# Feed-forward: norm statistics of 14 of 16 tiles in the stage in front, routing operations in pieces between the shared expert's products

**Profiler page.** The page is one execution under the profiler, slowest core; times in us unless marked ns, Lnnn a source line. Parts: engine busy times, 40 slices in busy tenths (PEclk is TensorE's granted clock), DMA queues, the critical chain, the costliest instruction groups (busy, mean ns, idle before and its releaser), DMA issues.

```text
span 2038.2 us, 37418 instructions
## 1 busy us (share of the span) xinstructions
PE 1744.0 (86%) x10964; PEld 1459.0 (72%) x10964; DVE 1310.9 (64%) x3843; ACT 918.5 (45%) x3071; POOL 918.0 (45%) x2063
## 2 busy tenths in 40 slices
PE   3778787999556999999998999999999997779990
PEld 2556566877445888887887887888888886668670
DVE  4676764322496888887887877878888863352222
ACT  2665662133334555545555455455555542211330
POOL 1544450600546654673574564466556544105006
PEclk9998986999777999999999999999999998869995
DMA  9200000223310111111111111211211121302224
GB/s 326 119 0 0 0 1 1 92 71 107 92 28 13 29 43 42 36 30 42 35 37 47 27 43 37 43 35 29 53 25 40 43 48 26 131 3 104 81 94 129
DMA packets 153895, 111.11 MB, mean 55 GB/s; under 512 B 109808, under 2 KB 139632, under 8 KB 152944
## 3 DMA queue, kind: packets, MB, share of 16 engines
q1 hardware_dynamic: 147568, 92.14, 16.2%
q0 software_dynamic: 6144, 16.79, 2.5%
HBM read 79.78 MB, written 34.21 MB: 56 GB/s over the span
## 4 chain that ended last, share of the span: by engine, by line
PE 73%; DVE 11%; issue 5%; POOL 4%; ACT 3%; DMA 2%; SPq 1%; DVEq 0%; POOLq 0%; ACTq 0%
PE bank L1218 10%; PE bank L1675 5%; PE bank L1384 5%; PE bank L905 5%; PE bank L849 4%; PE bank L928 3%; PE bank L1599 3%; PE bank L1431 3%; PE bank L1316 3%; PE bank L1556 3%; PE bank L1453 2%; PE bank L876 2%; PE bank L445 2%; PE bank L428 2%; POOL arena L1061 2%
## 5 line engine op out<-in xcount | busy, mean ns | idle before, releaser
L1242 DVE SCALAR_TENSOR_TENSOR arena<-bank,convw,arena 128x255 f32<-128x255 f32 (+2 forms) x768 | 327.9, 475 | 19.2 <-ACT arena L1232 10.2
L1218 PE MATMUL bank<-xT,big 128*128 128x256 f32 x1024 | 251.4, 391 | 5.3 <-DVE small L1352 2.9
L1502 POOL TENSOR_TENSOR arena<-arena 128x126 f32<-128x126 f32 (+22 forms) x496 | 177.2, 357 | 132.1 <-DMA arena<-in_eye 96.8
L1218 PEld LDWEIGHTS bank<-xT,big 128*128 128x128 f32 x1024 | 194.5, 197 | 31.1 <-DVE small L1352 3.7
L1504 POOL TENSOR_TENSOR arena<-arena 128x126 f32<-128x126 f32 (+22 forms) x496 | 184.5, 372 | 38.8
L680 POOL TENSOR_TENSOR arena<-arena,rsums 128x512 f32<-128x512 f32 x128 | 130.0, 1039 | 144.5 <-DVE rsums L540 144.5
L1232 ACT ACTIVATE arena<-bank,convw 128x256 f32<-128x256 f32 x256 | 105.6, 468 | 183.2 <-PE bank L1218 183.1
L1648 POOL TENSOR_TENSOR arena<-arena,small 128x1024 f32<-128x1024 f32 x32 | 60.7, 1898 | 277.5 <-DVE small L1640 276.5
L1061 POOL DMA_INDIRECT arena<-ys_rows,posi x64 | 61.7, 963 | 256.2 <-DMA ys_rows<-arena 237.3
L621 ACT ACTIVATE arena<-bank,negmax 128x256 f32<-128x256 f32 x256 | 118.4, 476 | 75.8 <-DVE negmax L534 74.5
L1384 PE MATMUL bank<-big,xT 128*128 128x256 f32 x512 | 127.4, 392 | 0.0
(11 more groups left out here) (285 smaller groups left out, 4382.7 us busy)
## 6 DMA issues: line engine op xcount, KB each, us to landing
wout<-in_wout SPq DMA_DIRECT2D x32, 512.0 KB, 4.2
arena<-xs_rows SPq DMA_DIRECT2D x26, 384.0 KB, 3.5
ys_rows<-arena SPq DMA_DIRECT2D x78, 128.0 KB, 1.7
arena<-u_blocks SPq DMA_DIRECT2D x32, 256.0 KB, 4.1
xs_rows<-in_zero SPq DMA_DIRECT2D x1, 4992.0 KB, 36.0
arena<-in_wde SPq DMA_DIRECT2D x2, 2048.0 KB, 17.2
big<-in_wqkv SPq DMA_DIRECT2D x1, 4096.0 KB, 17.6
u_blocks<-arena SPq DMA_DIRECT2D x128, 32.0 KB, 1.6
```

The lines of the kernel that those rows point to most:

```text
L1218: ins = nc.tensor.matmul(b[:, j, :], wqkv[:, k, w0 + j * P:w0 + (j + 1) * P], xT2[:, par, k, :], start=(k == 0), stop=(k == KD - 1))
L1242: ins = nc.vector.scalar_tensor_tensor(y[:, j, back:], b[:, j, 0:T - back], convw[:, 2 * p + s, 2 * e + j, TAPS - 1 - back:TAPS - back], y ...
L1502: psteps.link(nc.gpsimd.tensor_tensor(t, Yb[:, 0:nt, k:k + 1].to_broadcast([P, nt, w]), Ub[:, k, k + 1:].unsqueeze(1).to_broadcast([P, nt, ...
```

**Timings so far.**

| | us |
|---|---|
| median of 3 runs | 2042.89 |
| the profiled execution | 2040.02 |
| its span | 2038.2 |
| busy: PE / DVE / ACT / POOL | 1744.0 / 1310.9 / 918.5 / 918.0 |
| first feed-forward: last attention sum on x, first shared product, first slot transpose | 320.39, 351.31, 419.57 |
| second feed-forward: last delta sum on x, first shared product, first slot transpose | 1789.32, 1820.35, 1887.87 |

**Computes.**

```python
xf = layernorm(x)                                   # per token, over 256 features
probs = softmax(xf @ gate_w.T)                      # 8 experts
weights, indices = top_k(probs, 2); weights /= weights.sum()
out = sum over the two chosen e: weights_e * ((silu(xf @ w_gate[e]) * (xf @ w_up[e])) @ w_down[e])
sh = (silu(xf @ shw_gate) * (xf @ shw_up)) @ shw_down      # the shared expert, 352 wide
x = x + out + sigmoid(xf @ shgate_w) * sh
```

**Change tried.** The statistics of tiles 0 to 13 are taken by early_stats_dve: for the first feed-forward inside the last attention batch, behind its head groups 0 (6 tiles), 1 (6) and 3 (2); for the second inside the last rounds of the delta layer (5 tiles, 5 tiles, and 4 ahead of the last sum on x). stats_dve takes the last two tiles. For this st6 is carved from another stretch of memory. In the layer, choose_dve is cut into choose_dve, choose_second_dve and count_dve, place_dve into place_dve and expert_dve, with one of the shared expert's products between each two. count_pe stands at unit 4 where it stood at unit 2, and mix_act behind unit 4 where it stood behind unit 1.

```diff
--- before.py
+++ after.py
@@ -164,7 +164,7 @@
         ys_shared = carve(4 * D)
         ys = view(ys_shared, "p (a n) -> p a n", a=4)
         sact, shid = (view(ys_shared[:, 2 * T * c:2 * T * c + 2 * T], "p (a n) -> p a n", a=2) for c in range(2))
-        st6 = view(carve(NTILE * 6), "p (i n) -> p i n", i=NTILE)
+        st6 = view(carve(NTILE * 6, "small"), "p (i n) -> p i n", i=NTILE)
         mu, var, dmu, rs, nmr, m1, m2, mw = (view(carve(NTILE), "p (i n) -> p i n", n=1) for c in range(8))
         lg = view(carve(NTILE * 16), "p (i n) -> p i n", i=NTILE)
         eq, oh1, oh2, l2 = (view(carve(NTILE * E), "p (i n) -> p i n", i=NTILE) for c in range(4))
@@ -577,6 +577,8 @@
                 sums_dve(dve, a, G, 2)
                 if G == 1:
                     v_dve(dve, a, 1)
+                if prev and prep is None and G != 2:
+                    early_stats_dve(dve, 0, *{0: (0, 6), 1: (6, 12), 3: (12, 14)}[G])
                 if G == 0 and prep is not None:
                     prep_stats(dve, steps, prep)
                     prep_rsqrt(steps)
@@ -704,9 +706,15 @@
             return bank(b)[:, 0:KD * P].rearrange("p (k n) -> p k n", k=KD)
         LOADS = NSLOT // 3
 
+        def early_stats_dve(dve, rep, lo, hi):
+
+            dve.wait_ge(x_done, 2 * NBATCH * rep + (hi + 1) // 2)
+            for i in range(lo, hi):
+                nc.vector.bn_stats(st6[:, i, :], x[:, i, :])
+
         def stats_dve(dve, steps, rep):
 
-            for i in range(NTILE):
+            for i in range(NTILE - TT, NTILE):
                 ins = nc.vector.bn_stats(st6[:, i, :], x[:, i, :])
             steps.link(ins)
             nc.vector.tensor_tensor(mu, st6[:, :, 1:2], st6[:, :, 4:5], ALU.add)
@@ -783,8 +791,14 @@
             steps.link(nc.vector.tensor_copy(lg[:, :, 0:E + 1], rt[:, :, 0:E + 1]))
             l8 = lg[:, :, 0:E]
             first_max(steps, m1, l8, oh1)
-            steps.link(nc.vector.scalar_tensor_tensor(l2, oh1, -1e30, l8, ALU.mult, ALU.add))
+
+        def choose_second_dve(dve, steps):
+
+            steps.link(nc.vector.scalar_tensor_tensor(l2, oh1, -1e30, lg[:, :, 0:E], ALU.mult, ALU.add))
             first_max(steps, m2, l2, oh2)
+
+        def count_dve(dve, steps):
+
             steps.link(nc.vector.tensor_tensor(cnt[0][:, E:, :], oh1, oh2, ALU.add))
             for s in range(4):
                 a, b = cnt[s % 2], cnt[1 - s % 2]
@@ -818,6 +832,9 @@
             nc.vector.tensor_reduce(pos[:, 0, :], oh1, AX.X, ALU.add)
             steps.link(nc.vector.tensor_reduce(pos[:, 1, :], oh2, AX.X, ALU.add))
             nc.vector.tensor_scalar(posi[:, :, :], pos, -1.0, None, ALU.add).then_inc(pos_done, 1)
+
+        def expert_dve(dve, steps, rep):
+
             nc.vector.tensor_tensor(first, first, nt, ALU.add).then_inc(last_done, 1)
             dve.wait_ge(last_done, rep + 1)
             steps.link(nc.vector.tensor_tensor(c408, iota.unsqueeze(2).to_broadcast([P, 40, E]),
@@ -979,7 +996,7 @@
             units = 3 * NBATCH
             for u in range(units):
                 shared_up_pe(pe, rep, u, wsgu)
-                if u == 2:
+                if u == 4:
                     count_pe(pe, rep)
                 if u >= 2:
                     shared_down_pe(pe, rep, u - 2, wds)
@@ -1011,13 +1028,18 @@
                     turned_dve(dve, rep, b - 2)
             turned_dve(dve, rep, NBATCH - 1)
             choose_dve(dve, steps, rep)
-            for u in range(2):
+            shared_mul_dve(dve, rep, 0)
+            choose_second_dve(dve, steps)
+            shared_mul_dve(dve, rep, 1)
+            count_dve(dve, steps)
+            shared_mul_dve(dve, rep, 2)
+            place_dve(dve, steps, rep)
+            shared_mul_dve(dve, rep, 3)
+            expert_dve(dve, steps, rep)
+            mix_dve(dve, rep)
+            for u in range(4, 3 * NBATCH):
                 shared_mul_dve(dve, rep, u)
-            place_dve(dve, steps, rep)
-            mix_dve(dve, rep)
-            for u in range(2, 3 * NBATCH):
-                shared_mul_dve(dve, rep, u)
-                if u % 3 == 2 and u > 2:
+                if u % 3 == 2:
                     shared_x_dve(dve, rep, u // 3 - 1)
             shared_x_dve(dve, rep, NBATCH - 1)
             for s in range(NSLOT + 1):
@@ -1035,7 +1057,7 @@
             turned_act(act, rep, NBATCH - 2)
             for u in range(3 * NBATCH):
                 shared_act(act, rep, u)
-                if u == 1:
+                if u == 4:
                     mix_act(act, rep)
             for s in range(-1, NSLOT + 3):
                 if s + 1 < NSLOT:
@@ -1964,6 +1986,8 @@
                 if kind == "first":
                     for b in COMBINED[p]:
                         combine_dve(dve, steps, 0, b)
+                if kind == "tail" and p in (1, 2):
+                    early_stats_dve(dve, 1, 5 * p - 5, 5 * p)
 
         def gdn_act(act, g, par, kind):
             for p in range(PAIRS):
@@ -2024,6 +2048,7 @@
             steps.turn(base + STEPS_GDN * (NBATCH - 4))
             for g, kind in CLOSE:
                 gdn_dve(dve, steps, g, g % 2, kind)
+            early_stats_dve(dve, 1, 10, 14)
             add_x_dve(dve, NBATCH - 1)
 
         def gdn_all_act(act):
```

**Outcome.** The kernel needs nearly the same time, 0.49% less.

| | before | after |
|---|---|---|
| median us (10 runs each) | 2041.16 | 2028.54 |
| ratio after / before, 95% interval | | 0.9951 (0.9933 to 0.9969) |
| span of the profiled execution | 2038.2 | 2028.6 |
| idle of TensorE before the first transposes, first / second layer | 11.03 / 11.13 | 6.46 / 6.57 |

By the ratio the change saves 10.0 us of 2041, with an interval of 6.3 to 13.7. The forecast was 6.2. The timeline of the kernel after, start of the first feed-forward, answers to the earlier trace rows: columns are start, duration, engine, line, operation and, in brackets, the idle time before it and what ended it.

What follows compares the result with a forecast made beforehand. VectorE alone was taken to set the pace at each feed-forward's start, with TensorE idle 11.03 us. 2042.89 - 9.2 + 1.5 + 0.3 + 1.2 gave 2036.7 us, 0.3% less, between 2030.5 and 2042.0.

Steps and rivals of the forecast that it cites:

- Fourteen statistics out of the serial stretch, 9.2 us: Start of each feed-forward, TensorE idle: removing fourteen statistics of 0.329 us saves 4.6 us per layer, 9.2 us in both.
- 1.5 us given back in the last attention batch: Groups 0 and 1 each get six statistics, delaying the maxima that feed the exponentials by up to 1.3 us each.
- 0.3 us given back at the end of the delta layer: Five statistics, 1.6 us, mostly fit into VectorE's waits for TensorE, such as one of 5.27 us; 0.3 us comes back.
- 1.2 us given back by the split of the routing: Shared expert: unit 3's product, behind the placing operations, holds TensorE's down product 0.6 us longer, 1.2 us in both layers.
- The scatters stay hidden: Against the shared expert, scatters start about 5 us later, but the slots' load went at 405.03, slots began at 419.57.
- The split of the routing removes almost nothing from the path: Shared expert: splitting the routing saves almost nothing, since TensorE waited only 0.18 us at the third down product.

**Why the prediction was right in direction and missed a term.**

The main cause of the measured 10.0 us is the shorter serial stretch ahead of each feed-forward, 9.1 us. A second saving, 5.6 us in the two traces, lies in rounds of the delta layer into which the change puts nothing. Against both stand 2.5 us that come back at places that the traces show, and perhaps 2 more at the end of the delta layer. The terms that were forecast came to 6.2 us, and the same terms measured come to 6.6 us, but two of them missed in opposite directions (1.5 us given back was 0.1, 1.2 us was 2.1), so that this sum came out close by luck.

- **Fourteen statistics out of the serial stretch, 9.2 us: right.** TensorE's wait fell from 11.03 to 6.46 us in the first layer and from 11.13 to 6.57 us in the second. With all statistics taken three times it grew from 10.99 to 21.44 us and the stretches behind it kept their lengths within 0.2 us.
- **1.5 us given back in the last attention batch: wrong, it is 0.06 us.** At full clock the batch took 36.92 us with the early statistics added and 36.86 us without them. The maxima of two groups did come 0.5 us later each (289.10 - 282.20 = 6.90 us from one group's maxima to the next, against 6.41 us), but later groups wait for TensorE anyway and caught up. Idle time just before an operation was taken for all its slack; the slack sits also in the waits behind it.
- **0.3 us given back at the end of the delta layer: right at one place, not settled for the stretch.** In the kernel after, the copy that had waited 1.25 us for TensorE follows five statistics at once and starts 1.98 us behind the copy ahead of it, where it was 1.66 us. The whole stretch around these statistics, some 85 us up to the last sum on x, took 87.46 and 87.63 us in two executions of the change, against 84.95 and 85.08 us with the routing split alone, at a granted clock of 0.84 instead of 0.88. With fourteen statistics left out, so with none there, it took 87.38 us at 0.84. Up to 2.5 us may thus come back here, and whether through the early statistics is open.
- **1.2 us given back by the split of the routing: right in the mechanism, a little low in sum.** The down product behind the placing operations waits 0.70 us where it waited 0.18 us, and the first layer's products took 68.87 us instead of 68.26 us. In the second layer they took 69.00 us instead of 67.52 us. About 0.9 us of this is the clock: the first 24 matmuls took 8.35 us at a granted clock of 0.64, instead of 7.41 us at 0.73, so the full clock came back later. It belongs to the shorter gap and not to the split: the kernels with the short gap and the old routing took 68.3 to 68.6 us, and the split alone 68.0 us.
- **The scatters stay hidden: right.** The slots' load goes 10.0 us ahead of the first slot transpose, 14.5 us before.
- **"The split of the routing removes almost nothing from the path": this is the step that failed furthest.** In its own layer that holds. But with the routing split alone the kernel took 0.9983 and 0.9982 of the time before, 3.6 us less, while the unchanged kernel, run against itself, came out at 1.0000 (0.9984 to 1.0016). The split adds one VectorE instruction per layer, a wait. In the delta layer that moves a 0.2 us bubble of issue by one instruction, so that a 0.18 us operation that ScalarE waits for is no longer held for 1.80 us behind a GpSimd operation. TensorE's wait there is 1.66 us instead of 3.37 us, and the granted clock over the round is 0.96 instead of 0.92. Two rounds of the delta layer are shorter for it, 40.3 and 40.3 us instead of 43.4 and 42.8 us in the two profiled executions, 5.6 us in sum.

With measured terms the sum is: 9.1 from the gaps, less 0.1 in attention, 0.3 at the delta layer's end and 2.1 in the products (0.61 and 1.48), plus 5.6 in the delta layer, 12.2 us. The timed saving is 10.0 us (6.3 to 13.7) and on the repeat 10.4 us (6.9 to 13.9), so they agree within the measurement. With the 2.5 us of the delta layer's end in place of 0.3 the sum would be 10.0 us.

What stays open: the early statistics alone took 0.9974 and 0.9978 of the time before, 4.9 us less on average, where the same terms give about 8 us, inside the interval of the first run (2.2 to 8.2) and just outside that of the second (1.6 to 7.5). The end of the delta layer may hold about 2 us of the difference: it took 85.09 and 87.55 us there, against 85.05 and 83.24 us in the unchanged kernel. But the two profiled executions of this one kernel differ by 17 us, 2021.6 and 2038.3 us of span, at granted clocks of 0.929 and 0.921, so single stretches of them decide nothing. That instruction loads cause the bubble rests on their falling together with it and on the instruction counts; no kernel was built that moves the bubble and nothing else.

**What to carry to other kernels.**

Work taken out of a stretch in which every other engine waits enters the time nearly one to one (here 4.6 us in each layer, of which about 1 us came back in the second through the clock), and small pieces of it put between an engine's operations in a stage bound by another engine can be nearly free even where no idle time stands just before the next operation (here fourteen statistics of 0.33 us cost one attention batch 0.06 us). Where a variant is off from the sum of its stretches by a few microseconds, run the old kernel against itself and then compare round by round, also in the stages that the edit doesn't touch: one instruction more can decide there which of two engines comes first. If a short VectorE operation feeds the path and a long GpSimd operation starts within a fraction of a microsecond of it, let the order be set by a wait or by the code, not by luck.

**What the runs showed of the hardware.**

- A VectorE operation on 128 x 32 numbers took 1.80 to 1.85 us instead of 0.18 us when it started 0.08 to 0.13 us behind a GpSimd operation of 1.90 us, and ended within 0.1 us of it. The one that started 0.11 us ahead of it took 0.18 us.
- A bubble of about 0.2 us in VectorE's issue came back at the same instruction when a kernel was profiled again, with a 16 KB instruction load (1.38 MB in 84 packets on that queue, by the page) within 0.5 us behind it.
- Where TensorE's clock fell to 1.2 GHz in attention differed between executions of one kernel: the last batch of the statistics alone took 37.88 us in one and 40.57 us in the other.
- TensorE ran the transposes and router products behind the gap at 1.2 GHz whether the gap was 6.4, 11.0 or 21.4 us, and this stretch took 19.92 or 19.93 us each time.
- The granted clock of one stretch differed between executions where its own instructions were the same: the last attention batch took 39.19 us in both executions of the unchanged kernel and 36.86 and 36.85 us where only code behind it had changed.
